# Key matrix of the product-key layer loaded in pieces during the experts, two other loads tied to the transposed groups

**Profile.** How to read it: one execution, slowest core, us unless ns; L and a number is a source line. 1 busy time by engine, 2 the same in 40 slices (tenths; PEclk the granted TensorE clock), 3 DMA queues, 4 the chain that set the end, 5 groups by cost and what they waited for, 6 DMA issues and landing times.

```text
span 3016.5 us, 72621 instructions
## 1 busy us (share of the span) xinstructions
PE 2849.8 (94%) x28542; PEld 2196.3 (73%) x28542; DVE 1924.3 (64%) x6596; ACT 1203.2 (40%) x2713; POOL 479.4 (16%) x608
## 2 busy tenths in 40 slices
PE   8998969999999999999999999968999849999998
PEld 4894458777777777777777777545676539999998
DVE  4552477777777777777777776466777654444444
ACT  1332223434333333434333333235555515555554
POOL 0544300000000000000000000022343302333333
PEclk9999989999999999999999999999999969999999
DMA  3445200101010101001010101111221131222222
GB/s 139 150 127 192 79 1 19 37 23 33 23 33 23 33 23 33 31 25 36 23 33 23 33 23 33 36 36 40 69 84 57 54 116 33 37 38 36 40 36 32
DMA packets 93314, 148.90 MB, mean 49 GB/s; under 512 B 19936, under 2 KB 76128, under 8 KB 89760
## 3 DMA queue, kind: packets, MB, share of 16 engines
q1 hardware_dynamic: 72720, 107.83, 10.8%
q0 software_dynamic: 20112, 36.40, 5.9%
q10 hardware_dynamic: 144, 0.03, 0.0%
HBM read 95.93 MB, written 48.27 MB: 48 GB/s over the span
## 4 chain that ended last, share of the span: by engine, by line
PE 85%; DVE 6%; DMA 4%; ACT 2%; issue 2%; SPq 0%; POOL 0%; POOLq 0%; DVEq 0%; ACTq 0%
PE ps L998 16%; PE ps L817 15%; PE ps L2048 9%; PE ps L1063 8%; PE ps L2063 8%; PE ps L1032 4%; PE ps L979 4%; DMA arena<-ys_scratch,arena 3%; PE ps L416 2%; PE ps L427 2%; PE ps L1540 2%; PE ps L847 2%; PE ps L848 2%; PE ps L1496 1%; PE ps L1436 1%
## 5 line engine op out<-in xcount | busy, mean ns | idle before, releaser
L817 PEld LDWEIGHTS ps<-arena 128*128 128x128 f32 x4096 | 539.0, 193 | 30.1 <-ACT arena L825 3.3
L998 PE MATMUL ps<-arena 128*128 128x256 f32 x2048 | 550.2, 392 | 2.0 <-DVE arena L1008 1.0
L817 PE MATMUL ps<-arena 128*128 128x128 f32 x4096 | 542.0, 277 | 2.9 <-ACT arena L825 2.9
L998 PEld LDWEIGHTS ps<-arena 128*128 128x128 f32 x2048 | 354.7, 190 | 163.5 <-issue 133.3
L825 ACT ACTIVATE arena<-ps 128x256 f32<-128x256 f32 x512 | 195.3, 382 | 549.2 <-PE ps L817 548.9
L1063 PE MATMUL ps<-arena 128*16 128x256 f32 x4096 | 271.5, 383 | 10.8 <-DVE arena L1093 10.2
L2048 PE MATMUL ps<-arena 128*128 128x128 f32 x2272 | 268.0, 277 | 0.7 <-DVE arena L2120 0.7
L2048 PEld LDWEIGHTS ps<-arena 128*128 128x128 f32 x2272 | 261.9, 193 | 1.2 <-DVE arena L2120 1.1
L1781 POOL MEMSET arena<- 128x3072 f32 x1 | 2.7, 2657 | 1603.1 <-PE ps L998 1603.1
L2063 PE MATMUL ps<-arena 128*128 128x256 f32 x1136 | 256.8, 379 | 0.0
L1084 DVE SCALAR_TENSOR_TENSOR arena<-arena 128x128 f32<-128x128 f32 x256 | 73.8, 288 | 281.3 <-ACT arena L1075 281.3
(11 more groups left out here) (286 smaller groups left out, 4700.2 us busy)
## 6 DMA issues: line engine op xcount, KB each, us to landing
xw_scratch<-arena SPq DMA_DIRECT2D x32, 512.0 KB, 2.7
arena<-xw_scratch SPq DMA_DIRECT2D x256, 64.0 KB, 2.7
arena<-in_W SPq DMA_DIRECT2D x16, 1024.0 KB, 5.1
ys_scratch<-arena SPq DMA_DIRECT2D x71, 128.0 KB, 1.7
xn_scratch<-arena SPq DMA_DIRECT2D x32, 129.0 KB, 2.8
arena<-in_xT SPq DMA_DIRECT2D x8, 512.0 KB, 8.5
arena<-in_kinT SPq DMA_DIRECT2D x1, 4096.0 KB
arena<-in_xtb SPq DMA_DIRECT2D x32, 128.0 KB, 2.2
```

The lines of the kernel that those rows point to most:

```text
L817: m = e.matmul(bank(b)[:, 128 * i:128 * i + 128], kin[:, k, 2 * jp + i, :], xcT[:, k, 128 * blk:128 * blk + 128], start=(k == 0), stop=(k ...
L998: m = e.matmul(bank(7)[:, 0:256], G[blk % 2][:, j, :], kout[:, j, :], start=(j == 0), stop=(j == 31))
```

**Starting point.**

- time, median of 3 runs: 3018.41 us (3013.56 to 3018.81)
- the profiled execution's own time: 3018.32 us
- its span: 3016.5 us
- TensorE matmul busy: 2849.8 us (94%)
- VectorE, ScalarE, GpSimd busy: 64%, 40%, 16%
- share of the chain that ended last: TensorE, VectorE, DMA: 85%, 6%, 4%
- DMA engines, mean traffic: 49 GB/s
- `kin`, one DMA, issued at 232.9 us: 4096 KB
- `Wx`, `lbr`, `Wh`, issued at 233.4 to 234.9 us: 1024, 512, 1024 KB
- `kout[10:32]`, issued at 251.8 us: 2816 KB
- `kout[0:10]`, issued at 366.1 us: 1280 KB

**Task.**

```python
# layer 1: mixture of 8 experts, two per token, and a shared expert
h = gelu(einsum('nc,ech->enh', xf, W1e)); y = einsum('enh,ehc->enc', h, W2e)
out = (silu(xf @ w1) * (xf @ w3) @ w2 + einsum('ne,enc->nc', combine, y)) / 3
# layer 2: product keys, 4096 entries
o = einsum('bnd,bnhkd->bnhk', inputs, key_in[idx])
o = gelu(o) * softmax(scores)
out = einsum('bnhk,bnhkd->bnd', o, key_out[idx])
# layer 3: recurrence
a = x_t @ Wx + b + h @ Wh
# layer 4: attention and a second mixture of experts
```

**Change tried.**

`kin` is loaded in eight pieces of 512 KB, one behind every sixth store of the expert blocks, from the 6th to the 48th. For that the six `axs` buffers move out of the place of `kin`, and the `ayb` buffers go from eight to four. `Wx`, `lbr`, `h0` and `Wh` wait in addition for four transposed groups (`c_tr` at 8), `kout[10:32]` for six (`c_tr` at 12). The first matmul of the second stage waits for all eight pieces.

```diff
--- before.py
+++ after.py
@@ -207,10 +207,12 @@
 
         xcT = take(2, N + 16)
         after_a = arena.at
-        xT, axs_ = take(2, N), take(32, 256)
+        xT = take(2, N)
+        arena.at += 8192
         spare_at = arena.at
         silu_s, hs = take(512), take(4, 512)
         wq, kT = take(16, 256), take(16, 64)
+        axs = [take(256) for _ in range(2)]
         assert arena.at <= spare_at + 8192
         arena.at = spare_at + 8192
         w1, w3, w2 = take(2, 512), take(2, 512), take(4, 256)
@@ -221,11 +223,11 @@
         route_tab_at = arena.at
         Wa1, Wa2 = [take(2, 256) for _ in range(2)], [take(2, 256) for _ in range(2)]
         ahb, ahid = [take(2, 128) for _ in range(2)], [take(2, 128) for _ in range(2)]
-        NYA = 8
+        NYA = 4
         ayb = [take(256) for _ in range(NYA)]
+        axs += [take(256) for _ in range(4)]
         assert arena.at <= WORDS - 256
         NXA = 6
-        axs = [axs_[:, i] for i in range(NXA)]
         a_oh = take_at(after_a + 8192, 4, 8, 256, dt=f16).rearrange("p g t (n s) -> p g t n s", s=2)
         lgT = take_at(after_a + 12288, 2, 512)
         a_bk = take_at(spare_at + 14 * 256, 4 * 2 * 72 * 16, dt=f16).rearrange("p (g v t n s) -> p g v t n s", g=4, v=2, t=8, n=72)
@@ -712,14 +714,17 @@
             e.dma_start(kT, I["keysT"]).then_inc(s["wqk"], 16)
             for n in range(NBK):
                 expert_store_sync(e, n)
-            e.wait_ge(s["a_tr"], NBK)
-            e.dma_start(kin, I["kinT"]).then_inc(s["kin"], 16)
+                if n % 6 == 0 and 6 <= n <= 48:
+                    k, h = (n // 6 - 1) // 4, (n // 6 - 1) % 4
+                    e.dma_start(kin[:, k, 8 * h:8 * h + 8], I["kinT"][:, k, 8 * h:8 * h + 8]).then_inc(s["kin"], 16)
             e.wait_ge(s["a_dn"], NBK)
+            e.wait_ge(s["c_tr"], 8)
             e.dma_start(Wx, I["Wx"]).then_inc(s["wx"], 16)
             e.dma_start(lbr, I["lb"]).then_inc(s["wx"], 16)
             e.dma_start(h0, I["h0T"]).then_inc(s["wx"], 16)
             e.dma_start(Wh, I["Wh"]).then_inc(s["wx"], 16)
             e.wait_ge(s["kc_mm"], 4)
+            e.wait_ge(s["c_tr"], 12)
             e.dma_start(kout[:, 10:32], I["kout"][:, 10:32]).then_inc(s["kout"], 16)
             e.wait_ge(s["sh_dn"], 16)
             e.dma_start(kout[:, 0:10], I["kout"][:, 0:10]).then_inc(s["kout"], 16)
@@ -1110,7 +1115,7 @@
 
         def peer_tensor(e):
             e.wait_ge(s["kc"], 4)
-            e.wait_ge(s["kin"], 16)
+            e.wait_ge(s["kin"], 128)
             e.matmul(gate_ps, ident, Kc[:, 0, 0:256], start=True, stop=True).then_inc(s["g_on"], 1)
             for i in range(-2, NBLK):
                 past, mid, more, next_ = i >= 1, 0 <= i + 1 < NBLK, i + 2 < NBLK, i + 3 < NBLK
```

**Estimate beforehand.** The prediction took the chain of 64 gathers behind the experts to set the first stage's end. Of 15.4 us lost to loads, 8.8 us would remain, a gain of 6.6 us, giving 3012 us, range 3006 to 3018.

**After the run.** Change in run time: -0.18%.

| | before | after |
|---|---|---|
| time, median (10 runs each) | 3017.02 us (3013.56 to 3019.81) | 3011.28 us (3007.98 to 3013.94) |
| span of the profiled execution | 3016.5 us | 3010.0 us |
| first gather of routed rows starts | 235.42 us | 234.79 us |
| last gather starts | 350.29 us | 342.88 us |
| last down projection of the first stage ends | 366.05 us | 359.81 us |

The ratio is 0.9982, with a 95% interval of 0.9974 to 0.9989: the kernel became 5.7 us faster. In the profiled executions the whole of it lies in the first stage, which ends 6.2 us earlier; what follows takes as long as before.

A forecast was written before the change was run, and what follows sets the result against it.

The forecast's parts named there:

- A cost per MB on the gathers: Gathers behind the experts: 15.4 us lost for 9.3 MB, 1.66 us per MB; the remaining 5.3 MB still cost 8.8 us.
- No cost under the experts: While the experts run: 512 KB pieces of kin, each under 2 us, with four store buffers covering some 8 us, cause no wait.
- TensorE has idle time, so it doesn't take the place of the gathers: Stretch behind the experts: TensorE has idle time there, so it doesn't replace the gathers as limit; no size given.
- The pace of a gather: Gathers of routed rows behind the experts: undisturbed, one starts every 1.58 us, taken from the 11th to the last.
- Behind the stage nothing moved: What comes after the first stage shouldn't move.
- The size: Whole kernel: gain of 6.6 us, to 3012 us; faster by over 0.2% 0.50, within 0.2% 0.42, slower 0.08.

**Why the prediction was right, and where a step was off.**

**The main cause.** The kernel is faster because 4 MB of key matrix no longer load while GpSimd gathers the experts' rows back, 64 gathers whose last one sets the end of the first stage. The loads delay the gathers by 1.5 to 1.9 us for each MB, and the 4 MB now load while the experts run and TensorE is busy. That last gather starts 7.4 us earlier, the stage ends 6.2 us earlier and the kernel takes 5.7 us less (3017.02 to 3011.28 us). With the key matrix put back into one load behind the experts, and all else as changed, the time was 3018.02 us, the gain gone; with the pieces alone and the other loads where they had been it was 3011.29 us, the whole gain.

**A cost per MB on the gathers: right.** The prediction counted 15.4 us lost for 9.3 MB, and 8.8 us still lost for the 5.3 MB that the change only moves to a later time. Against a kernel in which nothing loads beside the gathers, the kernel before loses 14.9 us and the one after 8.1; over five kernels, with 2.5 to 9.3 MB beside the gathers, the cost is 1.5 to 1.9 us for each MB, early or late. So the gates that hold back the recurrence weights and output keys bring little: they move the loads from the first gathers to later ones, and the time is the same (3011.28 us with them, 3011.29 us without). What a later time could bring was shown by holding the loads back until the last group is transposed: 3004.27 us for the output keys, 3000.72 us with the recurrence weights too.

The Trainium skill says in "DMA: Bandwidth & Descriptors", in the section "Queues, rings and completion order", that each DMA engine takes turns between the queues that have work for it. The trace agrees so far as it shows it: beside a load the gathers go on but slowly. On the chain that ended last one of them takes 9.68 us from its start to its landing in the kernel before, and in the kernel after the two that start as a load is issued take 5.11 and 8.70 us, against 2.7 us with no load.

**No cost under the experts: right.** Eight pieces of 512 KB and half the store buffers left TensorE busy 135.87 of 136.40 us, and the first gather of the routed rows started no later (234.79 against 235.42 us). Over the four kernels that load the matrix in pieces it started at 234.50 to 236.18 us, over the two that load it behind the experts at 234.74 and 235.42.

**"TensorE has idle time, so it doesn't take the place of the gathers": right for the limit, but with a cost that was left out.** In the kernel after, the chain that ended last runs over the gathers alone from the first to the last of them. TensorE worked without a gap up to 300 us and then waited 8.8 us for the last groups. Behind the longest of these waits, 5.3 us, its granted clock was 0.50 for 2 us; the transposes and the down projection that close the stage took 9.4 instead of 8.3 us, and so 6.2 of the 7.4 us reached the end of the stage. With the recurrence weights and output keys out of the gathers' way too, TensorE does come in: the 41st and the 49th gather wait for its transposes of an earlier group, and the last gather starts only 8.0 us before that of the kernel after, where 11.1 us were lost.

**The pace of a gather: right as a mean, not as a pace.** The prediction took 1.58 us as the undisturbed pace from a stretch that had pauses of its own. Undisturbed it is 1.54 us at first, but 3.0 us are lost later with no load at all, and over all 63 gaps of a kernel that loads nothing beside its gathers the mean is 1.59. That is why the sum came out close.

**Behind the stage nothing moved: right.** It took 2648.2 us before and 2648.0 after. That the two agree to 0.2 us is in part chance: in the profiled executions of all six kernels this part took 2641.9 to 2648.4 us.

**The size: close, in part by luck.** The prediction put the gain at 6.6 us. What the gathers lose to the loads fell by 6.8 us (14.9 to 8.1); the first gather started 0.6 us earlier and the lower clock took 1.1 us back, and the prediction had neither. The measured gain of 5.7 us is 0.18%, just inside the 0.2% that the prediction gave a chance of 0.42, and not above it, which it gave 0.50.

**What to carry to other kernels.**

When a chain of small gathers sets the end of a stage, count the MB that are loaded beside it and price them by the delay per MB in the trace: here a load put under a stretch that TensorE fills cost nothing that the times show, and one that was only moved along the chain cost about the same again (1.5 to 1.9 us per MB). A gate that delays a load is worth something when it takes the load past the last gather; ask then when its data are first needed. A shorter chain can also leave TensorE one long wait at the end (here 5.3 us instead of 1.2) with a lower clock behind it, so the end of the stage, not the end of the chain, is what counts.

**What the runs showed that was not expected.**

The 43rd of the 64 gathers starts late in all six kernels that were run. With no load beside it, in the kernel that holds the recurrence weights and the output keys back until the gathers are through, the timeline of GpSimd shows

```profile
298.23 0.94 POOL L204 DMA_INDIRECT arena<-ys_scratch,arena  x1 [0.46 <-DMA arena<-ys_scratch,arena]
301.25 0.95 POOL L204 DMA_INDIRECT arena<-ys_scratch,arena  x1 [2.08 <-issue]
```

and the kernel before has 2.27 us there too, at another time (317.72 us). It falls on the same gather, not on the same moment, and nothing that the profile shows ends the wait; what it is stays open.

TensorE's clock is the other point. After a wait of 5.3 us the granted clock of the next 2 us was 0.50, and eight transposes took 1.94 us; after a wait of 1.3 us, with nothing beside the gathers, the clock stayed at 1.00 and they took 1.17. The length of the wait alone doesn't order them. With the output keys alone held back until the gathers are through, a wait of 2.1 us was followed by 1.00 and 1.16 us, and one of 2.8 us by 0.50 and 1.94; with the key matrix in pieces and no gates, one of 2.0 us was followed by 0.61 and 1.62.
